# Attention of a graph kernel: scores, products and transposes each in one run per tile, over a ring of seven PSUM banks

### What does this kernel compute?

```python
def _transformer_conv(x, src, dst, Wq, bq, Wk, bk, Wv, bv, Ws, bs, heads):
    n = x.shape[0]                       # 3125 nodes of 128 features
    C = Wq.shape[1] // heads             # 2 heads of 64
    q = (x @ Wq + bq).reshape(n, heads, C)
    k = (x @ Wk + bk).reshape(n, heads, C)
    v = (x @ Wv + bv).reshape(n, heads, C)
    qi = q[dst]
    kj = k[src]
    vj = v[src]
    alpha = jnp.sum(qi * kj, axis=-1) / np.sqrt(C)
    amax = jax.ops.segment_max(alpha, dst, num_segments=n)
    ex = jnp.exp(alpha - amax[dst])
    denom = jax.ops.segment_sum(ex, dst, num_segments=n)
    a = ex / denom[dst]
    msg = vj * a[..., None]
    out = jax.ops.segment_sum(msg, dst, num_segments=n).reshape(n, heads * C)
    return out + x @ Ws + bs
...
h = _transformer_conv(x, src, dst, Wq1, bq1, Wk1, bk1, Wv1, bv1, Ws1, bs1, HEADS)
h = jax.nn.relu(h)
return _transformer_conv(h, src, dst, Wq2, bq2, Wk2, bk2, Wv2, bv2, Ws2, bs2, HEADS)
...
x = _layernorm(x + _L1_gnn_ref(x, ...), axis=-1)
```

### What does the change do?

Scores and transposes share a ring of seven banks, in place of four and three. In one step TensorE now makes all 14 scores of tile t, then all products of tile t-2, then all transposes of tile t-1; the exponentials of a tile move to the start of the next step, and VectorE masks all chunks of tile t before it copies anything. A score of chunk 7 or later waits for the mask seven chunks before it. In the first step of a layer the first scores go between the projections, the values are projected after the scores, and the keys' bias is added by ScalarE in place of VectorE.

```diff
-        psS, psT, psO = ps[0:4], ps[4:7], ps[7]
-        ORDER = (0, 1, 2, 3, 4, 5, 6, 7, 8, 12, 13, 9, 10, 11)
-        ON_V, ON_A = (1, 4, 7, 10), (0, 2, 3, 5, 6, 8, 12, 9, 11)
+        psR, psO, psQ = ps[0:7], ps[7], ps[4:8]
+        RING = len(psR)
+        ON_V, ON_A = (1, 4, 7, 10), (0, 2, 3, 5, 6, 8, 9, 11, 12)
...
+        def score_bank(t, k):
+
+            return psR[k % 4] if is_int(t) and t == 0 else psR[k % RING]
+
+        def turn_bank(i):
+            return psR[min(i, NT - 2) % RING]
+
+        def last_turned(b):
+
+            return b + RING if b + RING < NT - 1 else b
...
             def scores(t, par, j):
                 if j == 0:
                     pe.wait_ge(z["q_laid"], t + 1)
-
-                if not is_int(t) or t * CH + j >= 2:
-                    pe.wait_ge(z["masked"], (t * CH + (j - 2)) * 2 + 2)
+                if is_int(t) and t == 0:
+                    pe.wait_ge(z["k_ok"], j + 1)
+
+                if is_int(t) and t == 1 and j == 0:
+                    pe.wait_ge(z["v_ok"], len(groups))
+                    pe.wait_ge(z["masked"], NT)
                 for hd in range(HEADS):
-                    own = slice(HD * hd, HD * (hd + 1))
-                    nc.tensor.matmul(psS[2 * ((par + j) % 2) + hd][0:R, 0:cw[j]], q_now[par][own, :],
+                    own, k = slice(HD * hd, HD * (hd + 1)), HEADS * j + hd
+                    if is_int(t) and t == 0:
+                        if k >= 4:
+                            pe.wait_ge(z["masked"], k - 3)
+                    elif k >= RING:
+                        pe.wait_ge(z["masked"], t * NT + (k - RING + 1))
+                    elif not is_int(t) or t >= 2:
+                        chunk_out(pe, t - 2, last_turned(k))
+                    nc.tensor.matmul(score_bank(t, k)[0:R, 0:cw[j]], q_now[par][own, :],
                                      kT[own, CW * j:CW * j + cw[j]], start=True, stop=True).then_inc(z["qk"], 1)
...
-                if 3 <= i < 12:
-                    chunk_out(pe, u, i - 3)
-                elif i < 3 and (not is_int(u) or u >= 1):
-                    chunk_out(pe, u - 1, i + 9)
+                if i < RING:
+                    if inside(u + 1):
+                        pe.wait_ge(z["masked"], (u + 1) * NT + (i + RING + 1))
+                    else:
+                        chunk_out(pe, u - 1, last_turned(i))
+                elif i < NT - 1:
+                    chunk_out(pe, u, i - RING)
...
+            def first_step():
+
+                for j in range(CH):
+                    project(j)
+                    if j in (3, 5):
+                        scores(0, 0, j - 3)
+                        scores(0, 0, j - 2)
+                for j in range(4, CH):
+                    scores(0, 0, j)
+                pe.wait_ge(z["q_ok"], CH)
+                for j in range(len(groups)):
+                    values(j)
+
             def step(t, par):
                 u, up, w = t - 1, 1 - par, t - 2
+                if is_int(t) and t == 0:
+                    first_step()
+                    return
                 if inside(t):
-                    scores(t, par, 0)
-                    scores(t, par, 1)
+                    for j in range(CH):
+                        scores(t, par, j)
+                if inside(w):
+                    if not is_int(w) or w >= 1:
+                        pe.wait_ge(z["fin_ok"] if layer == 2 else z["r_ok"], w)
+                    for c in range(CH):
+                        product(w, c)
                 if inside(u):
                     turns(u, up, 0, 3)
...
-                if inside(t):
-                    scores(t, par, 2)
-                    scores(t, par, 3)
                 if inside(u):
-                    turns(u, up, 3, 6)
+                    turns(u, up, 3, NT)
...
-                if inside(u):
-                    turns(u, up, 12, 14)
-                    turns(u, up, 9, 12)
-                    chunk_out(pe, u, 12)
-                    for c in range(CH):
-                        product(u, c)
...
                 if inside(u):
-                    for i in (0, 2, 3, 5):
+                    for n in range(4):
+                        exps(u, up, n)
+                if inside(w):
+                    sums_out(w, par)
+                if inside(u):
+                    for i in ON_A:
                         turned_out(u, i)
...
                 if inside(t):
-                    mask(0)
-                    mask(1)
-                if inside(u):
-                    turned_out(1)
-                if inside(w):
-                    finish(w, par, then)
-                if inside(t):
-                    mask(2)
-                    mask(3)
-                if inside(u):
-                    turned_out(4)
-                if inside(t):
-                    mask(4)
-                    mask(5)
-                if inside(u):
-                    turned_out(7)
+                    for j in range(CH - 1):
+                        mask(j)
                 if inside(t):
                     mask(6)
...
+                if is_int(t) and t == 0:
+                    values_out()
                 if inside(u):
+                    turned_out(1)
+                if inside(w):
+                    finish(w, par, then)
+                if inside(u):
+                    turned_out(4)
+                    turned_out(7)
                     turned_out(10)
                 if layer == 2 and inside(w):
                     center(w, par, then)
```

More of the change, by code:

```diff
@@ L1385, in turned @@
         def turned(u, i):
-            return u * NT + (ORDER.index(i) + 1)
+            return u * NT + (i + 1)
         def chunk_out(eng, u, i):
@@ L1425, in _ @@
             pool.wait_ge(z["one"], 1)
-            pool.wait_ge(z["q_ok"], CH)
+            pool.wait_ge(z["q_ok"], 1)
             def lay_q(t, par):
@@ L1434, in _ @@
             lay_q(0, 0)
+            pool.wait_ge(z["q_ok"], CH)
             def step(t, par):
@@ L1449, in _, with project @@
         def _(pe):
-            for j in range(CH):
+            pe.wait_ge(z["one"], 1)
+            def project(j):
                 if j >= 2:
@@ L1453, in _, with values @@
                     pe.wait_ge(z["k_ok"], j - 1)
-                nc.tensor.matmul(ps[j % 2][:, 0:cw[j]], W["q"][:, :], inT[:, CW * j:CW * j + cw[j]], start=True, stop=True).then_inc(z["q_ps"], 1)
-                nc.tensor.matmul(ps[2 + j % 2][:, 0:cw[j]], W["k"][:, :], inT[:, CW * j:CW * j + cw[j]], start=True, stop=True).then_inc(z["kk_ps"], 1)
+                nc.tensor.matmul(psQ[j % 2][:, 0:cw[j]], W["q"][:, :], inT[:, CW * j:CW * j + cw[j]], start=True, stop=True).then_inc(z["q_ps"], 1)
+                nc.tensor.matmul(psQ[2 + j % 2][:, 0:cw[j]], W["k"][:, :], inT[:, CW * j:CW * j + cw[j]], start=True, stop=True).then_inc(z["kk_ps"], 1)
+            def values(j):
                 g, k = groups[j]
-                if j >= 2:
-                    pe.wait_ge(z["v_ok"], j - 1)
+                if j >= 4:
+                    pe.wait_ge(z["v_ok"], j - 3)
                 for i in range(k):
-                    to = ps[4 + j % 2][0:R, i * D:(i + 1) * D]
+                    to = psQ[j % 4][0:R, i * D:(i + 1) * D]
                     last = nc.tensor.matmul(to, inT[:, (g + i) * R:(g + i + 1) * R], W["v"][:, :], start=True, stop=True)
                 last.then_inc(z["v_ps"], 1)
[L1463 to L1466, removed]
             def product(u, c):
@@ L1493, in turn @@
                     pe.wait_ge(z["exp_ok"], u * 4 + (hd + 1 + 2 * (c > 0)))
-                if 3 <= i < 12:
-                    chunk_out(pe, u, i - 3)
-                elif i < 3 and (not is_int(u) or u >= 1):
-                    chunk_out(pe, u - 1, i + 9)
+                if i < RING:
[5 more added lines that the diff above has]
+                    chunk_out(pe, u, i - RING)
                 for b in range(cw[c] // R):
                     n = 4 * c + b
-                    to = psT[i % 3][0:R, b * R:(b + 1) * R] if c < CH - 1 else psO[0:R, 128 * (hd + 1):128 * (hd + 1) + R]
-                    last = nc.tensor.transpose(to, S[up][:, hd, n * R:(n + 1) * R], eye[0:R, 0:R])
+                    at = b * R if c < CH - 1 else 128 * hd
+                    last = nc.tensor.transpose(turn_bank(i)[0:R, at:at + R], S[up][:, hd, n * R:(n + 1) * R], eye[0:R, 0:R])
                 last.then_inc(z["t_ps"], 1)
@@ L1528, in step @@
                     nc.tensor.transpose(psO[:, 128:128 + R], rows[par][:, 0, :], eye[0:R, 0:R]).then_inc(z["r_ps"], 1)
-                if inside(t):
-                    scores(t, par, 4)
-                    scores(t, par, 5)
-                if inside(u):
-                    turns(u, up, 6, 9)
-                if inside(t):
-                    scores(t, par, 6)
-                if inside(w):
-                    pe.wait_ge(z["fin_ok"] if layer == 2 else z["r_ok"], w + 1)
-                if inside(u):
-                    turns(u, up, 12, 14)
```

(47 more changed lines are left out.)

### What does the profiler show before the change?

How to read it: one execution, slowest core, us unless ns; L and a number is a source line. 1 busy time by engine, 2 the same in 40 slices (tenths; PEclk the granted TensorE clock), 3 DMA queues, 4 the chain that set the end, 5 groups by cost and what they waited for, 6 DMA issues and landing times. The chain is left out here.

```text
span 2047.9 us, 53122 instructions
## 1 busy us (share of the span) xinstructions
PE 1958.0 (96%) x19165; PEld 1634.9 (80%) x19165; DVE 1438.9 (70%) x4141; ACT 1287.0 (63%) x2275; POOL 663.0 (32%) x802
## 2 busy tenths in 40 slices
PE   1699999999999999999998999999998999999998
PEld 1599999999999999999985777777776677777777
DVE  4787878777887877778635666666664666776665
ACT  1476766767676676767654666666663666666665
POOL 3566576566657656665310000000000000000000
PEclk8799999999999999999999999999999999999999
DMA  3012111111211111121013222222211232222220
GB/s 82 6 38 76 41 39 49 67 39 39 73 44 39 47 69 39 39 73 40 34 66 125 70 91 94 94 93 70 88 63 64 99 103 94 79 98 101 101 101 8
DMA packets 43019, 137.00 MB, mean 67 GB/s; under 512 B 9191, under 2 KB 24360, under 8 KB 36485
## 3 DMA queue, kind: packets, MB, share of 16 engines
q1 hardware_dynamic: 38484, 128.24, 17.5%
q0 software_dynamic: 4400, 6.80, 1.4%
HBM read 91.83 MB, written 43.20 MB: 66 GB/s over the span
## 5 line engine op out<-in xcount | busy, mean ns | idle before, releaser
L854 PE MATMUL ps<-matrixT,x_rows 125*128 125x256 f32 (+1 forms) x2500 | 563.6, 377 | 0.1
L1670 DVE CUSTOM_DVE_ANT_0 scores_l<-ps,bias_rows_l 125x500 f32<-125x500 f32 (+1 forms) x700 | 396.7, 619 | 212.6 <-issue 212.6
L854 PEld LDWEIGHTS ps<-matrixT,x_rows 125*128 125x128 f32 x2500 | 461.3, 190 | 48.5 <-issue 0.2
L1575 ACT COPY weightsT_l<-ps 125x500 f32<-125x500 f32 x400 | 229.7, 575 | 289.0 <-PE ps L1502 288.4
L942 ACT COPY matrixT<-ps 125x500 f32<-125x500 f32 (+2 forms) x800 | 381.8, 658 | 45.8 <-PE ps L842 44.4
L1502 PEld LDWEIGHTS ps<-eye,scores_l 125*125 125x125 f32 x2500 | 287.9, 188 | 118.2 <-issue 105.1
L842 PE MATMUL ps<-high_weights,low_onehot 64*125 64x125 f32 x6300 | 373.9, 274 | 5.2 <-DVE high_weights L722 3.3
L842 PEld LDWEIGHTS ps<-high_weights,low_onehot 64*125 64x125 f32 x6300 | 358.5, 187 | 24.1 <-issue 18.5
L1567 ACT ACTIVATE scores_l<-scores_l,neg_max_l 125x1500 f32<-125x1500 f32 x200 | 318.0, 1594 | 20.6 <-DVE neg_max_l L1705 20.6
L1502 PE MATMUL ps<-eye,scores_l 125*125 125x125 f32 x2500 | 325.2, 281 | 4.0 <-ACT weightsT_l L1575 2.7
L1487 PE MATMUL ps<-kT_l,q_tile_l 64*125 64x500 f32 (+1 forms) x1400 | 319.1, 567 | 6.6 <-DVE chunk_max_l L1670 4.8
(11 more groups left out here) (152 smaller groups left out, 1600.5 us busy)
## 6 DMA issues: line engine op xcount, KB each, us to landing
bias_rows_l<-bias SPq DMA_DIRECT2D x50, 1562.5 KB, 6.6
bias<-bias SPq DMA_DIRECT2D x75, 500.0 KB
x_rows<-in_x SPq DMA_DIRECT2D x1, 1562.5 KB
bias<-bias SPq DMA_DIRECT2D x25, 62.5 KB
x<-x_rows SPq DMA_DIRECT2D x25, 62.5 KB
x_rows_l<-x SPq DMA_DIRECT2D x25, 62.5 KB
out<-rows_l SPq DMA_DIRECT2D x25, 62.5 KB
dst_int<-in_dst SPq DMA_DIRECT2D x1, 402.8 KB
```

The lines of the kernel that those rows point to most:

```text
L854: last = nc.tensor.matmul(psG[:, BASES * SPLIT * side:BASES * (SPLIT * side + SIDE[side])], x[:, h, :], MT[side][:, 0:SIDE[side], BASES * ...
L1575: nc.scalar.copy(PT[i][:, 0:cw[c]], psT[i % 3][0:R, 0:cw[c]]).then_inc(z["pa_ok"], 1)
L1670: V.tensor_tensor_reduce(S[par][:, hd, lo:hi], psS[2 * ((par + j) % 2) + hd][0:R, 0:cw[j]], bias[par][0:R, lo:hi], 1.0, FLOOR, ALU.add, AL ...
```

### What were the times without the change?

| what | value |
|---|---|
| median of three runs | 2037.31 us (2036.69 to 2038.35) |
| the profiled execution | 2049.78 us, span 2047.9 us |
| busy over the span | TensorE 96%, VectorE 70%, ScalarE 63%, GpSimd 32% |
| granted TensorE clock, 1600 to 2000 us | 1.00 |
| TensorE busy, 1200 to 1500 and 1600 to 2000 us | 100% |
| TensorE busy, 1000 to 1100, 1500 to 1600 us | 91.25%, 92.42% |
| layer 2: first projection, first products (TensorE's timeline) | 1563.21 us, 1606.16 us |
| layer 1: first projection, first products | 1078.87 us, 1121.71 us |

### What was predicted before the run?

TensorE was taken to set the pace in attention, one layer-2 tile every 18.13 us. The sum was 2037.3 + 15.6 (layer 2's tiles) - 9 (layer starts) - 0.5 = 2043.4 us; predicted 2043, range 2029 to 2054.

### Faster or slower?

New time over old: 0.9959, so close to no change.

The changed kernel takes 2029.57 us (median of 6 runs, 2028.93 to 2030.69) against 2038.16 us: 8.6 us less, a ratio of 0.9959 with an interval of 0.9946 to 0.9972. It is faster, where slower was forecast; 2029.57 us lies at the lower edge of the range.

A forecast was written before the change was run, and what follows sets the result against it.

The forecast's parts named there:

- Layer 1 gains nothing: Layer 1's steady tiles: the run of scores, waiting for masks, lasts 6.1 us against 6.05 today, so no gain worth counting.
- half a microsecond a tile: Steady tiles: fewer switches between kinds of work would save TensorE about half a microsecond.
- 0.5 us for the whole kernel: Last term of the sum: 0.5 us subtracted from the whole kernel's time, with no working given.
- The start of the layers, 9 us forecast: Start of each layer: about 38 us in place of 42.95, 4 to 5 us less per layer, about 9 in all.
- Layer 2, 0.7 us a tile lost: Layer 2's steady tiles: masks wait behind centering and normalizing; period about 18.85 us, 0.7 more for some 22 tiles, 15.6 lost.
- the run of scores, forecast at 6.85 us: Layer 2's steady tile: first mask at 2.1 us rather than 1.3, so the scores last about 6.85 us.
- The rival outcome of about 2017 us: Layer 1 keeps half a microsecond on 23 full tiles, layer 2 loses nothing: about 2017 us; no own chance, faster 0.23.

### Why the kernel became faster, and where the prediction failed

The main cause of the 8.6 us: the start of both layers takes less time; with the first scores among the projections and the values behind them TensorE waits 1.0 us there, where it waited 4.9 (layer 1) and 4.0 (layer 2). This gives 7.0 us by itself (the kernel before with the new start alone took 2030.15 us against 2037.17). Of the regrouped steady tiles layer 1 gains about as much (0.67 us a tile, 14.7 us) as layer 2 loses (about 14 us). The forecast had the start and the loss of layer 2, and left the gain of layer 1 out.

- **"Layer 1 gains nothing": this step failed.** The forecast saw that fewer changes of kind (from scores to transposes or products and back) save TensorE half a microsecond a tile, and then took it all back because the long run of scores must wait for masks; its sum kept 0.5 us for the whole kernel, without a working. The wait is there, but it caps the scores alone, which went from 6.05 to 5.95 us (6.1 forecast). The saving stands in the transposes, whose sum fell from 6.04 to 5.55 us, and in the small operations, 0.42 to 0.33; no mask can take it back. 22 tiles at 0.67 us are 14.7 us, and with them the forecast's sum of 2043.4 us would have been 2028.7, against 2029.57 measured; that it comes so close is partly luck, as the next two points show. That changes of kind cost TensorE time was measured: with seven banks kept and the products broken into four pieces, six more changes in a step, the period rose from 17.56 to 18.81 us, above the 18.23 of the kernel before, and the kernel to 2088.09 us. So the larger ring does not bring the gain by itself; whether it has a share in it is open.
- **The start of the layers, 9 us forecast: right in mechanism, about right in size.** The traces of the two kernels show 4.2 and 5.8 us; the new start alone measured 7.0 us. The waits are 6.9 us of the traces' 10.0; the rest is about what TensorE's clock cost the kernel before at the start of layer 2 (an estimate of 3.3 us), which the forecast did not have in view; so the size is partly luck. The part that varies most is the first projections: the same 500-column projection is recorded with 1.87 us at first and 1.00 us later. The granted clock says the same: a mean of 0.88 between the lower level (1.2 GHz) and the upper (2.4) from 1565 to 1575 us in the kernel before, and the upper level, 1.00, from 1536 to 1546 in the changed one, in both kernels right behind a few microseconds in which TensorE mostly waited for the last rows of layer 1. In the changed kernel layer 2's first scores came 6.90 us after its first projection, against 9.49 us in the kernel before with the new start alone.
- **Layer 2, 0.7 us a tile lost: right, by two misses that cancel.** The mechanism was as forecast: in layer 2 VectorE centers and normalizes behind its last copy, the next tile's masks wait behind that, and the scores wait for the masks. With VectorE's centering moved ahead of three copies the scores fell to 5.95 us and the kernel to 2001.11 us. The period was forecast at 18.85 us and measured at 18.84. But the run of scores, forecast at 6.85 us, took 6.77 only in the first steps, which are written out, and 7.17 and 7.61 in those that VectorE runs in a loop: there the first mask starts 0.59 or 1.02 us after normalizing starts, against 0.28 in written-out steps. With VectorE's loop written out the scores took 6.78 us in every step, the period was 18.28 and the kernel took 2016.90 us. And the rest of the tile took about 11.5 us in place of 12.0, the same saving that was left out in layer 1.
- **The rival outcome of about 2017 us, in which layer 1 keeps its half microsecond a tile and layer 2 loses nothing, was half true.** Layer 1 kept it; layer 2 lost about 14 us in its tiles. Each half should have had its own chance.

That masks wait in order behind centering and normalizing is what the changed kernel's timeline shows: by layer 1's 1.19 us from the first score to the first mask, a mask could have started at 1815.3 us, but it came only behind the normalizing. The Trainium skill, "PSUM — Partial Sum Buffer", section "Engine vs sequencer instructions", says that VectorE's queue is strictly first in, first out. The trace agrees: the normalizing ended at 1816.30 us and the mask started at 1816.97.

### What carries over to other kernels?

When work of an engine that was in slack is put right behind another's run, ask what stands between its last item of one step and its first of the next: here 2 us of centering with a wait for GpSimd, and VectorE's loop behind them, cost 28 us, and moving five instructions gave them back (2001.11 us against 2029.57). On an engine that shows 100% busy, price the changes between kinds of work from the starts of the groups, once for each kind: a limit found on one kind (scores behind masks) does not take back what another kind (transposes) has saved.

### What was not expected of the hardware?

- A change of kind on TensorE costs more than expected: with the products broken into pieces, six more changes in a step, the tile took 1.25 us longer, or about 0.2 us each, with no idle time shown on the matmuls. The five changes that the new order saves in a tile of layer 1 (six in place of eleven) were worth 0.67 us, about 0.13 each if all of it is theirs; both are estimates from starts of groups.
- VectorE's loop costs time when the first instruction of a step is on the path: from the start of normalizing to the first mask it is 1.02 us in one of the two steps of the loop's body and 0.59 in the other, 0.28 in written-out steps; writing the loop out took 12.7 us off. The Trainium skill, "Advanced Engine Details and Errata", section "Control Flow Timing", gives about 108 ns for a compare-and-branch. The 0.43 us between the two steps of the body is more than that, and no run here shows what else lies in it.
- The start of a layer differed by up to 3 us with the same instructions there, in step with the granted clock of TensorE: the first scores came 6.90 and 8.43 us after the first projection in the changed kernel, with a mean granted clock of 1.00 and 0.81 over the first 10 us, and 9.49 and 9.93 us in the kernel before with the new start, with 0.72 and 0.68.
